# LN1 of chunk 1 in pairs with ScalarE square roots, row matmuls eight at a time in column groups, chunks 2 and 3 turned by DMA, and an interleaved head

## The chip, the cores and the metric

The kernel runs on the 8 cores of one Trainium2 chip; each core takes one sequence of the batch, and no core talks to another. The metric is the device time in microseconds (us) of the slowest core. Engines are named as in the profile: PE is TensorE's matmul, PEld its weight load, DVE is VectorE, ACT ScalarE, POOL GpSimd, SP SyncE (which here only issues DMAs).

## The reference, cut

x has shape (8, 2048, 1024). Two residual layers follow each other, each behind a layer norm (LN1, LN2):

```python
def _L0_attn_ref(x, w_qkva, gamma):      # D = 1024
    h = _rmsnorm(x, gamma)
    q, kv, a = split(einsum('bnd,ed->bne', h, w_qkva), 3)
    a = sigmoid(a)
    y = scan along n: y[n] = a[n] * y[n-1] + kv[n]
    return q * y

def _L0_ffn_ref(x, W1, b1, W2, b2, Wg, bg):   # E = 8 experts, H = 128
    gate = softmax(x @ Wg + bg)
    h = relu(einsum('bsd,edh->bseh', x, W1) + b1)
    y = einsum('bseh,eho->bseo', h, W2) + b2
    return einsum('bse,bseo->bso', gate, y)

x = x + _L0_attn_ref(_layernorm(x), ...)
x = x + _L0_ffn_ref(_layernorm(x), ...)
```

## The kernel before

**Tiling and stages.** A core's 2048 tokens are cut into 4 chunks of 512 (TC), a chunk into 4 tiles of 128 tokens (NT). D = 1024 is 8 blocks of 128 (KC). Each chunk c has a phase A (projections, scan, first residual) and a phase F (experts, second residual). TensorE's order is A(0), A(1), F(0), A(2), F(1), A(3), F(2), F(3). Weights stay in SBUF as bf16; matmuls have 128x128 weights and 512 moving columns.

**Phase A** (`phase_a`) has 8 groups j. A group has three projections of 8 matmuls each (L543, 24 in all): for a, for kv and for q. ScalarE takes the sigmoid of the first (L550), VectorE scans over the second (L556), keeps the carry (L561) and multiplies by the third (L565). The sum with x makes x2: on GpSimd (L579), in chunk 0 on VectorE (L575), where TensorE has turned x by four fp32 transposes (L571). After each projection stands a hook (j, 0), (j, 1) or (j, 2): other work that is emitted at that place of every engine's order. PSUM is a ring of five banks taken in that order.

**LN1** works token-major: two BATCH_NORM_STATS2 and one aggregate a tile (`ln1_bn`, L260 and L262), the reciprocal root by a bit trick and three Newton steps on VectorE (`ln1_small`, `newton`, L242 to L252), the bias (L269), one ScalarE normalization a tile into xn (`ln1_norm`, L275), then 32 TensorE transposes a chunk (`ln1_turn`, L287), each 8 of them evicted by two ScalarE operations that multiply by gamma (L293) into h, which phase A's matmuls read. For chunk 1 this stands in A(0): statistics at (4,2) and (5,2), `ln1_small` at (6,0) and (6,1), normalizations at (6,2) and (7,0), turns at (7,1) and (7,2). For chunks 2 and 3 it stands in F(0) and F(1): statistics after experts 0 to 3, `ln1_small` after experts 4 to 6, normalizations at ("h",7) and ("y",0), turns at ("y",3) to ("y",6).

**Rows.** LN2 and the gate need, for every token, the 8 gate products, the mean and the mean square of x2. `cs_step` casts x2[k] to bf16 (L346) and squares it (L347, buffer sqr). `rows_step` then does two matmuls for block k, with the weights wgx (gate and 1/D) and sele (1/D), 128 columns wide of which 10 are used, accumulated in one bank psR (L355, L357); it stands at (k+2, 0). `rows_out` copies the bank, `fwd_transposes` turns it, and `ln2_small` computes LN2 and the softmax on [128, 4, 10] small operands.

**Phase F** (`phase_f`) has 8 experts (8 matmuls L602 and one L606 each) and 8 output tiles (one matmul L623 and 8 L626 each). VectorE adds a tile to x2 (L629) and SP stores two tiles at a time (L634). After the stores SP issues the loads of x for the chunk after next (L218), each behind the store of the same place.

**Head.** Tokens of chunk 0 arrive tile by tile; for each tile `head_stats` (statistics, maximum, ScalarE square root), `head_norm` (reciprocal L410, bias L411, normalization) and `head_turn` (8 transposes L418) run, with matmuls on a zeroed tile between them (`idle_mm`, L401). The multiplications by gamma are shared by VectorE (L446) and ScalarE (L449).

Every engine runs its list in order (`Lane`); a wait blocks all that stands behind it on that engine. DMAs of SP and GpSimd are issued in the order of their lists.

## Time and profile before

| | |
|---|---|
| Median of 3 runs | 355.77 us (355.56 to 356.2) |
| Profiled execution | 356.42 us |
| Its span, slowest core (core 3) | 354.9 us |
| Spans of the 8 cores | 352.1 to 354.9 us |
| PE busy | 340.9 us, 96%, 1665 instructions |
| DVE busy | 183.0 us, 52% |
| ACT busy | 107.1 us, 30% |
| POOL busy | 47.0 us, 13% |

The span is from the first to the last instruction of a core; the execution's time has 1.5 us around it. Busy PE counts a matmul from its start to its modelled end, so matmuls that follow each other closely overlap in it: the chain in order of time tells better what each one costs. The granted clock is the share of TensorE's 2.4 GHz that it is given; 0.5 is the lower level, 1.2 GHz.

### The profile page before, as it was taken

What the parts mean: (1) busy time and instruction counts of PE and PEld (TensorE: products, weight loads), DVE (VectorE), ACT (ScalarE), POOL (GpSimd) and SP (SyncE); (2) the same over time, 40 slices, a digit from 0 to 9 for tenths busy, and PEclk for the clock granted to TensorE, in tenths of its full rate; (3) what the DMA queues carried; (4) which work ended last, traced back from release to release, by engine and by line L of the source; (5) the groups of instructions that cost most, each with busy time, mean ns of one, the idle gap of its engine ahead of it and who ended that gap; (6) DMA issues with size and microseconds to landing.
All of it is one profiled execution on the core that took longest, in us unless ns stands there. A gap on an engine that the chain in (4) does not pass through costs nothing.

```text
span 354.9 us, 5010 instructions; the slowest of 8 cores (352.1 to 354.9 us)
## 1 busy us (share of the span) xinstructions
PE 340.9 (96%) x1665; PEld 161.0 (45%) x1665; DVE 183.0 (52%) x416; ACT 107.1 (30%) x168; POOL 47.0 (13%) x61
## 2 busy tenths in 40 slices
PE   7599999789999999999999999999999999999995
PEld 3345454354444444454444444454444444444442
DVE  0825359622678369533468449423577335533332
ACT  2371313465225310543415310543425430200000
POOL 4750000011121210000212120000221210000000
PEclk9789999969999999999999999999999999999999
DMA  7999999999930300078840300176200300064033
GB/s 163 170 151 165 224 221 169 218 181 171 208 128 1 122 0 0 2 166 249 125 171 3 116 3 3 42 167 206 59 2 1 119 2 0 22 173 164 0 120 118
DMA packets 10393, 38.39 MB, mean 108 GB/s; under 512 B 1592, under 2 KB 1880, under 8 KB 9344
## 3 DMA queue, kind: packets, MB, share of 16 engines
q0 software_dynamic: 3200, 14.70, 23.2%
q1 hardware_dynamic: 7168, 23.38, 23.0%
q8 instruction: 14, 0.23, 0.3%
q14 instruction: 11, 0.09, 0.1%
HBM read 40.15 MB, written 8.42 MB: 137 GB/s over the span
## 4 chain that ended last, share of the span: by engine, by line
PE 90%; DVE 3%; DMA 2%; ACT 2%; issue 1%; DVEq 0%; SPq 0%; ACTq 0%
PE ps L543 45%; PE ps L626 16%; PE ps L602 16%; DMA xtok<-xt 2%; PE ps L357 2%; PE ps L623 2%; PE ps L606 2%; PE ps L355 2%; PE ps L287 2%; DVE bst L260 1%; ACT xn L275 1%; PE ps L514 1%; PE ps L401 1%; PE ps L418 1%; PE ps L571 1%
## 5 line engine op out<-in xcount | busy, mean ns | idle before, releaser
L543 PE MATMUL ps<-pb,wq 128*128 128x512 bf16 x768 | 175.8, 382 | 1.0 <-DVE pb L446 0.6
L543 PEld LDWEIGHTS ps<-pb,wq 128*128 128x128 bf16 x768 | 75.2, 98 | 88.9 <-issue 4.9
L602 PE MATMUL ps<-pb,w 128*128 128x512 bf16 x256 | 60.5, 379 | 0.0
L626 PE MATMUL ps<-h1g,w 128*128 128x512 bf16 x256 | 60.5, 379 | 0.0
L579 POOL TENSOR_TENSOR xb<-xb,sc 128x512 f32<-128x512 f32 x24 | 30.4, 1266 | 185.1 <-DVE sc L565 129.9
L556 DVE TENSOR_TENSOR_SCAN sc<-asig,carry,ps 128x512 f32<-128x512 f32 x24 | 30.7, 1280 | 46.2 <-PE ps L543 36.3
L550 ACT ACTIVATE asig<-ps 128x512 f32<-128x512 f32 x32 | 19.1, 596 | 92.5 <-PE ps L543 70.1
L629 DVE TENSOR_TENSOR xb<-ps,xb 128x512 f32<-128x512 f32 x32 | 22.1, 691 | 42.3 <-PE ps L626 42.3
L602 PEld LDWEIGHTS ps<-pb,w 128*128 128x128 bf16 x256 | 25.0, 98 | 30.0
L626 PEld LDWEIGHTS ps<-h1g,w 128*128 128x128 bf16 x256 | 25.1, 98 | 29.1
L608 DVE SCALAR_TENSOR_TENSOR h1g<-ps,grep 128x512 bf16<-128x512 f32 x32 | 21.9, 685 | 18.7 <-PE ps L606 18.4
L565 DVE TENSOR_TENSOR sc<-ps,sc 128x512 f32<-128x512 f32 x32 | 22.1, 692 | 12.0 <-PE ps L543 11.4
L275 ACT ACTIVATE xn<-xtok,nb,r 128x1024 bf16<-128x1024 f32 x12 | 14.1, 1232 | 38.3 <-DVE nb L269 37.8
L346 ACT ACTIVATE pb<-xb 128x512 bf16<-128x512 f32 x32 | 20.0, 624 | 4.4 <-POOL xb L579 4.4
L293 ACT ACTIVATE pb<-ps,gam 128x512 bf16<-128x512 bf16 x24 | 15.0, 684 | 17.6 <-PE ps L287 17.6
L347 ACT ACTIVATE sqr<-xb 128x512 bf16<-128x512 f32 x32 | 19.8, 619 | 0.0
L260 DVE BATCH_NORM_STATS2 bst<-xtok 128x6 f32<-128x512 f32 x24 | 15.4, 682 | 7.6 <-DMA xtok<-xt 7.6
L556 DVE TENSOR_TENSOR_SCAN sc<-asig,ps 128x512 f32<-128x512 f32 x8 | 9.8, 1220 | 15.4 <-PE ps L543 13.8
L401 PE MATMUL ps<-grep 128*128 128x512 bf16 x41 | 13.3, 486 | 1.9 <-DVE grep L187 1.9
L357 PE MATMUL ps<-sqr,sele 128*128 128x512 bf16 x32 | 12.1, 379 | 0.1
L355 PE MATMUL ps<-pb,wgx 128*128 128x512 bf16 x32 | 12.2, 381 | 0.0
L606 PE MATMUL ps<-gro,w1b 128*128 128x512 bf16 x32 | 12.1, 379 | 0.0
(98 smaller groups left out, 187.0 us busy)
## 6 DMA issues: line engine op xcount, KB each, us to landing
xtok<-xt SPq DMA_DIRECT2D x12, 512.0 KB, 10.9
outd<-xb SPq DMA_DIRECT2D x12, 512.0 KB, 4.3
wq<-wqd POOLq DMA_DIRECT2D x7, 768.0 KB, 25.9
grep<-gscr SPq DMA_DIRECT2D x4, 1024.0 KB, 5.9
xb<-xd SPq DMA_DIRECT2D x8, 512.0 KB, 6.0
w<-xt POOLq DMA_DIRECT2D x4, 512.0 KB, 31.6
xb<-xd POOLq DMA_DIRECT2D x4, 512.0 KB, 51.1
w<-w1d POOLq DMA_DIRECT2D x2, 1024.0 KB, 56.9
```

The source lines that it names most:

```text
L346: t1 = ACT.do(lambda e: e.activation(xbf_of[c][:, k, :], src, AF.Copy), C[c]["x2"][k], prior)
L347: t2 = ACT.do(lambda e: e.activation(sqr[b][:], src, AF.Square), C[c]["x2"][k], sq_free[b])
L355: PE.do(lambda e: e.matmul(psR[bank][:], wgx[:, k, :], xbf_of[c][:, k, :], start=(k == 0), stop=False), t1, psR_free[bank] if k == 0 else ...
L357: t = PE.do(lambda e: e.matmul(psR[bank][:], sele[:], sqr[b][:], start=False, stop=(k == KC - 1)), t2, ms["sele"])
L543: mm[i] = PE.do(lambda e, k=k: e.matmul(ps[banks[i]][:], wq[:, j, i, k, :], hbc[:, k, :], start=(k == 0), stop=(k == KC - 1)), h[k] if j = ...
L556: sn = DVE.do(lambda e: e.tensor_tensor_scan(sc[s][:], asig[asl][:], ps[bk][:], init, ALU.mult, ALU.add), sg, mm[1], sc_free[s], st["carry ...
L565: at = DVE.do(lambda e: e.tensor_tensor(sc[s][:], ps[bq][:], sc[s][:], ALU.mult), mm[2], cy)
L579: x2 = POOL.do(lambda e: e.tensor_tensor(xc[:, j, :], xc[:, j, :], sc[s][:], ALU.add), at, x_t[c][j])
L602: PE.do(lambda e, k=k: e.matmul(ps[b][:], w1[:, e_, k, :], xbf_of[c][:, k, :], start=(k == 0), stop=False), C[c]["xbf"][k] if e_ == 0 else ...
L608: mt = DVE.do(lambda e: e.scalar_tensor_tensor(h1g[:, e_, :], ps[b][:], 0.0, grep[:, e_, :], ALU.max, ALU.mult), t, C[c]["gi"], st["h1g"])
L626: t = PE.do(lambda e, e_=e_: e.matmul(ps[b][:], w2[:, d, e_, :], h1g[:, e_, :], start=False, stop=(e_ == E - 1)), C[c]["h1g"][e_], w2_t[d ...
L629: o = DVE.do(lambda e: e.tensor_tensor(xc[:, d, :], ps[b][:], xc[:, d, :], ALU.add), t, C[c]["cs"][d][1], C[c]["cs"][d][2])
```

## The change

In words:

- **Rows.** wgx and sele have 32 columns instead of 128. `rows_step` runs at k = 3 and k = 7 only, and does the eight matmuls of four blocks in a row, each into one of four groups of 32 partitions of psR; `ln2_small` adds the four groups by a tensor_reduce in place of the copy. sqr has four buffers instead of three.
- **LN1 of chunk 1.** Statistics of two tiles, maximum, ScalarE square root, reciprocal and bias, then the two normalizations: at (4,2), (5,0), (5,1) for tiles 0 and 1 and at (5,2), (6,0), (6,1) for tiles 2 and 3. The turns move to (6,2), (6,2), (7,0) and (7,1).
- **Chunks 2 and 3.** The transposes by TensorE and their evictions are replaced by four transposing DMAs from SP at ("y",1), [128 x 1024] bf16 each, SBUF to SBUF, and by 8 VectorE multiplications by gamma in place at ("y",5) and ("y",6). Each of these waits for all four DMAs.
- **Head.** Of the statistics of tile i+1, the first half stands before the reciprocal of tile i and the second half behind its bias.

```diff
-        wgx = sb("wgx", [128, KC, 128], BF16)
+        wgx = sb("wgx", [128, KC, 32], BF16)
-        sele = sb("sele", [128, 128], BF16)
+        sele = sb("sele", [128, 32], BF16)
-        NSQ = 3
+        NSQ = 4
+        sd1 = sb("sd1", [128, NT], F32)
...
-        def ln1_bn(c, i):
-            for h in range(2):
+        def ln1_bn(c, i, halves=(0, 1)):
+            for h in halves:
...
+        def ln1_turn_dma(c, i):
+
+            t = SP.dma(lambda e: e.dma_start(out=h_of[c][:, :, i * 128:(i + 1) * 128], in_=xn[:, i, :],
+                                             transpose=True),
+                       turn_ch[i], C[c]["xn"][i], C[c - 1]["pe_q"])
+            xn_free[i] = t
+            C[c].setdefault("turned", []).append(t)
+
+        def ln1_gamma(c, k):
+            C[c]["h"][k] = DVE.do(lambda e: e.tensor_scalar_mul(h_of[c][:, k, :], h_of[c][:, k, :], gam[:, k:k + 1]),
+                                  gam_t, *C[c]["turned"])
...
-            t0 = DVE.do(lambda e: e.tensor_copy(tmi[:], psT[:].rearrange("p (t m) -> p t m", m=128)[:, :, 0:10]),
-                        psT_tok)
+            t0 = DVE.do(lambda e: e.tensor_reduce(
+                tmi[:], psT[:].rearrange("p (t g m) -> p t m g", g=4, m=32)[:, :, 0:10, :], AX.X, ALU.add), psT_tok)
...
             bank = c % 2
-            b, t1, t2 = C[c]["cs"][k]
-            PE.do(lambda e: e.matmul(psR[bank][:], wgx[:, k, :], xbf_of[c][:, k, :], start=(k == 0), stop=False),
-                  t1, psR_free[bank] if k == 0 else None, wg_t, tick=False)
-            t = PE.do(lambda e: e.matmul(psR[bank][:], sele[:], sqr[b][:], start=False, stop=(k == KC - 1)),
-                      t2, ms["sele"])
-            sq_free[b] = t
+            for kk in range(k - 3, k + 1):
+                n = 2 * (kk % 2)
+                b, t1, t2 = C[c]["cs"][kk]
+                for w, src, tok in ((wgx[:, kk, :], xbf_of[c][:, kk, :], t1), (sele[:], sqr[b][:], t2)):
+                    t = PE.do(lambda e, n=n, kk=kk, w=w, src=src: e.matmul(
+                        psR[bank][32 * n:32 * n + 32, :], w, src, start=(kk < 2), stop=(kk > KC - 3)),
+                        tok, psR_free[bank] if k == 3 else None, wg_t, ms["sele"])
+                    n += 1
+                sq_free[b] = t
...
-        def head_stats(i):
-            ln1_bn(0, i)
-            t = DVE.do(lambda e: e.tensor_scalar_max(va[:, i:i + 1], mv[:, i, 1:2], 9.765625e-33), C[0]["bn"][i])
-            C[0].setdefault("sd", {})[i] = ACT.do(lambda e: e.activation(vv[:, i:i + 1], va[:, i:i + 1], AF.Sqrt), t, wt)
+        def quick_sd(c, lo, hi):
+
+            t = DVE.do(lambda e: e.tensor_scalar_max(va[:, lo:hi], mv[:, lo:hi, 1], 9.765625e-33),
+                       C[c]["bn"][hi - 1], C[0]["sd"] if c else None)
+            return t
+
+        def quick_sqrt(c, lo, hi, t):
+            C[c]["sd"] = ACT.do(lambda e: e.activation(sd1[:, lo:hi], va[:, lo:hi], AF.Sqrt), t, wt)
+
+        def quick_r(c, lo, hi):
+            t = DVE.do(lambda e: e.reciprocal(r1[:, lo:hi], sd1[:, lo:hi]), C[c]["sd"],
+                       C[c - 1]["xn"][NT - 1] if c else None)
+            C[c]["r1"] = DVE.do(lambda e: e.scalar_tensor_tensor(nb1[:, lo:hi], mv[:, lo:hi, 0], -1.0, r1[:, lo:hi],
+                                                                 ALU.mult, ALU.mult), t)
...
         head_stats(0)
-        head_stats(1)
+        head_stats(1, (0,))
         head_norm(0)
         head_turn(0)
         idle_mm(3)
-        head_stats(2)
+        head_stats(1, (1,))
+        head_stats(2, (0,))
         head_norm(1)
...
             for k in range(KC - 1):
                 add(hooks, (k + 1, 2), lambda k=k: cs_step(c, k))
-                add(hooks, (k + 2, 0) if k < KC - 2 else (k + 1, 2), lambda k=k: rows_step(c, k))
+                if k == 3:
+                    add(hooks, (k + 2, 0), lambda k=k: rows_step(c, k))
...
-        for n in range(NT):
-            add(hk, (4 + n // 2, 2), lambda n=n: ln1_bn(1, n))
-        slices(hk, lambda: ln1_small(1), [(6, 0), (6, 0), (6, 1)])
-        for i in range(NT):
-            add(hk, (6, 2) if i < 2 else (7, 0), lambda i=i: ln1_norm(1, i))
+        quick = {}
+        for lo, j in ((0, 4), (2, 5)):
+            add(hk, (j, 2), lambda lo=lo: (ln1_bn(1, lo), ln1_bn(1, lo + 1), quick.update({lo: quick_sd(1, lo, lo + 2)})))
+            add(hk, (j + 1, 0), lambda lo=lo: (quick_sqrt(1, lo, lo + 2, quick[lo]), quick_r(1, lo, lo + 2)))
+            add(hk, (j + 1, 1), lambda lo=lo: (ln1_norm(1, lo), ln1_norm(1, lo + 1)))
         add(hk, (5, 0), lambda: gate.update(t=gate_sums()))
-        for kp, p in enumerate([(7, 1), (7, 1), (7, 2), (7, 2)]):
+        for kp, p in enumerate([(6, 2), (6, 2), (7, 0), (7, 1)]):
             add(hk, p, lambda kp=kp: ln1_turn(1, kp))
...
-            for kp in range(4):
-                add(hooks, ("y", kp + 3), lambda kp=kp: ln1_turn(c, kp))
+            for n in range(NT):
+                add(hooks, ("y", 1), lambda n=n: ln1_turn_dma(c, n))
+            for k in range(KC):
+                add(hooks, ("y", 5 + k // 4), lambda k=k: ln1_gamma(c, k))
```

## Rows read from the trace of the kernel before

**Rows 1.** The page, part 1: busy us of each engine, share, instructions.

```profile
PE 340.9 (96%) x1665; PEld 161.0 (45%) x1665; DVE 183.0 (52%) x416; ACT 107.1 (30%) x168; POOL 47.0 (13%) x61
```

**Rows 2.** The page, part 4: the chain that ended last, share by line.

```profile
PE ps L543 45%; PE ps L626 16%; PE ps L602 16%; DMA xtok<-xt 2%; PE ps L357 2%; PE ps L623 2%; PE ps L606 2%; PE ps L355 2%; PE ps L287 2%; DVE bst L260 1%; ACT xn L275 1%; PE ps L514 1%; PE ps L401 1%; PE ps L418 1%; PE ps L571 1%
```

**Rows 3.** Groups of instructions: busy us, mean ns of one, idle before and releaser.

```profile
L543 PE MATMUL ps<-pb,wq 128*128 128x512 bf16 x768 | 175.8, 382 | 1.0 <-DVE pb L446 0.6 <-ACT pb L293 0.4
...
L556 DVE TENSOR_TENSOR_SCAN sc<-asig,ps 128x512 f32<-128x512 f32 x8 | 9.8, 1220 | 15.4 <-PE ps L543 13.8 <-ACT asig L550 1.6
...
L324 ACT ACT_TABLE_LOAD x4 | 5.1, 1283 | 17.9 <-DVE s L322 17.9
L260 DVE BATCH_NORM_STATS2 bst<-w 128x6 f32<-128x512 f32 x8 | 5.1, 676 | 0.0
...
L355 PEld LDWEIGHTS ps<-pb,wgx 128*128 128x128 bf16 x32 | 3.2, 99 | 3.9 <-issue 0.3
...
L446 DVE TENSOR_SCALAR pb<-ps,gam 128x512 bf16<-128x512 bf16 x4 | 1.7, 478 | 3.0 <-PE ps L418 3.0
```

**Rows 4.** The chain in order of time, four pieces: start us, us, what.

```profile
87.48 0.22 PE ps L355
87.70 0.21 PE ps L357
...
87.91 3.45 PE ps L543 x16
...
153.20 0.45 PE ps L287 x8
```

**Rows 5.** Timeline, 50 to 76 us: start, us, instructions [idle before <-releaser].

```profile
53.09 1.27 DVE L260 BATCH_NORM_STATS2 bst<-w 128x6 f32<-128x512 f32 x2
...
62.52 0.17 DVE L266 TENSOR_SCALAR va<-mv 128x4 f32<-128x4 f32 x1
...
65.48 0.16 DVE L252 SCALAR_TENSOR_TENSOR r<-bb,rr 128x4 f32<-128x4 f32 x1
...
67.24 0.69 DVE L565 TENSOR_TENSOR sc<-ps,sc 128x512 f32<-128x512 f32 x1
...
70.05 2.36 ACT L275 ACTIVATE xn<-w,nb,r 128x1024 bf16<-128x1024 f32 x2
...
72.56 1.54 PE L287 MATMUL ps<-identb,xn 128*128 128x128 bf16 x13 [0.86 <-ACT xn L275]
```

**Rows 6.** Busy by stretch, 70 to 80 us: each engine, PEclk, DMA share, GB/s.

```profile
70.00:75.00 5.00, 2.74 (x18) 1.91 (x18) 1.37 (x2) 4.07 (x6) 1.07 (x2) 0.65 0.98 166
75.00:80.00 5.00, 5.00 (x31) 2.96 (x30) 1.38 (x2) 2.44 (x6) 0.00 (x0) 0.67 1.00 196
```

**Rows 7.** Timeline, phase F of chunk 0, output tiles, and the next phase A.

```profile
145.50 4.63 ACT L275 ACTIVATE xn<-xtok,nb,r 128x1024 bf16<-128x1024 f32 x4 [19.88 <-DVE nb L269]
...
150.18 4.22 SPq L634 DMA_DIRECT2D outd<-xb  x2
...
158.08 0.69 DVE L629 TENSOR_TENSOR xb<-ps,xb 128x512 f32<-128x512 f32 x1 [1.70 <-PE ps L626]
...
162.59 7.07 PE L543 MATMUL ps<-pb,wq 128*128 128x512 bf16 x32
```

**Rows 8.** The page, part 6, DMA issues: count, KB each, median us to landing.

```profile
outd<-xb SPq DMA_DIRECT2D x12, 512.0 KB, 4.3
...
grep<-gscr SPq DMA_DIRECT2D x4, 1024.0 KB, 5.9
...
outd<-xb SPq DMA_DIRECT2D x8, 256.0 KB, 2.4
```

**Rows 9.** Timeline, the head.

```profile
13.53 1.24 ACT L275 ACTIVATE xn<-xtok,nb,r 128x1024 bf16<-128x1024 f32 x1 [0.18 <-DVE nb L411]
...
20.82 0.61 PE L418 MATMUL ps<-identb,xn 128*128 128x128 bf16 x8
...
22.01 2.28 PE L543 MATMUL ps<-pb,wq 128*128 128x512 bf16 x8 [0.59 <-DVE pb L446]
```

More of the change, by code:

```diff
@@ L256, in newton @@
             yield t
-        def ln1_bn(c, i):
-            for h in range(2):
+        def ln1_bn(c, i, halves=(0, 1)):
+            for h in halves:
                 t = DVE.do(lambda e, h=h: e.bn_stats(
                     bst[:, i, h, :], tok_of[c][:, i, h * TC:(h + 1) * TC]), xt_t[c][i])
-            C[c]["bn"][i] = DVE.do(lambda e: e.bn_aggr(mv[:, i, :], bst[:, i, :, :].rearrange("p a b -> p (a b)")), t)
+            if 1 in halves:
+                C[c]["bn"][i] = DVE.do(lambda e: e.bn_aggr(mv[:, i, :], bst[:, i, :, :].rearrange("p a b -> p (a b)")), t)
         def ln1_small(c):
@@ L373, in fwd_transposes @@
             C[c]["fwd"] = t
+        turn_ch = [chan(f"d_turn{i}") for i in range(NT)]
         bounce_ch = {n: chan(f"d_b{n}") for n in ("go", "gi")}
@@ L402, in idle_mm, with head_stats @@
                       ms["junk"], tick=False)
-        def head_stats(i):
-            ln1_bn(0, i)
-            t = DVE.do(lambda e: e.tensor_scalar_max(va[:, i:i + 1], mv[:, i, 1:2], 9.765625e-33), C[0]["bn"][i])
-            C[0].setdefault("sd", {})[i] = ACT.do(lambda e: e.activation(vv[:, i:i + 1], va[:, i:i + 1], AF.Sqrt), t, wt)
+        def quick_sd(c, lo, hi):
[9 more added lines that the diff above has]
+                                                                 ALU.mult, ALU.mult), t)
+        def head_stats(i, halves=(0, 1)):
+            ln1_bn(0, i, halves)
+            if 1 in halves:
+                quick_sqrt(0, i, i + 1, quick_sd(0, i, i + 1))
         def head_norm(i):
-            t = DVE.do(lambda e: e.reciprocal(r1[:, i:i + 1], vv[:, i:i + 1]), C[0]["sd"][i])
-            C[0]["r1"] = DVE.do(lambda e: e.scalar_tensor_tensor(nb1[:, i:i + 1], mv[:, i, 0:1], -1.0, r1[:, i:i + 1],
-                                                                 ALU.mult, ALU.mult), t)
+            quick_r(0, i, i + 1)
             ln1_norm(0, i)
@@ L435, in build_program @@
         idle_mm(3)
-        head_stats(3)
+        head_stats(2, (1,))
+        head_stats(3, (0,))
         head_norm(2)
@@ L439, in build_program @@
         idle_mm(3)
+        head_stats(3, (1,))
         head_norm(3)
```

## The prediction

> **What bounds the kernel now.** I read the page's busy time first: TensorE is busy 340.9 of 354.9 us [rows 1]. Then the chain that ended last, by line: nearly all of it is matmuls, L543, L626 and L602 [rows 2]. The chain in order of time shows what one costs: sixteen 512-column matmuls in 3.45 us, 0.216 us each, the row matmuls L355 and L357 0.22 and 0.21 us, eight 128-column transposes 0.45 us [rows 4]. One matmul alone lasts 0.38 us from start to end [rows 3]; the 0.16 us above 0.216 is latency, hidden while the next one streams. From 84 us to the last matmul TensorE has no gap worth the name. So there each matmul taken away is worth its 0.216 us, and work on other engines is free as long as it is not late. TensorE waits in two places only: in the head before 22.0 us [rows 9], and at the end of phase A of chunk 0, where the transposes of chunk 1 stand before xn is ready [rows 5]. In that place the granted clock is 0.65 and 0.67 over two stretches of 5 us [rows 6]: the lower level, 1.2 GHz, for a good part of them, after some 4 us of mostly idle TensorE.
>
> **Row matmuls.** Before: 64 x 0.216 = 13.8 us, all on the path. After: 8 steps of 8 matmuls, each with 32 weight columns, the four of one round in four column groups. No row of before shows column groups. If four of them stream together and nothing else is lost, a step is two rounds, 0.43 us, 3.5 us in all. If they do not overlap and the array also empties on entry and on exit, a step is 8 x 0.216 + 2 x 0.16 = 2.05 us, 16.4 us in all. I take 0.95 us: two rounds (0.43), the latency exposed twice (0.33) and two weight loads of 0.1 us that nothing covers. I lie near the low end because the four write disjoint partitions of psR and load disjoint columns, so nothing in the operands orders them. Sum 7.6 us, gain 6.2 (10.3 to a loss of 2.6). The waits don't move: step k=3 stays at (5,0) and k=7 where it was, sqr has a fourth buffer, and tensor_reduce over 160 elements in place of a copy of 40 on VectorE costs some 0.1 us, in an LN2 chain that has slack.
>
> The Trainium skill, "TensorE: Matmul & The Clock Gate" (Part 3), gives 2.38x for three column tiles and 3.07x for four row tiles; by 3.07x a round would be 0.28 us. "TensorEngine Tiling (Array Packing)" (Key Properties) says that a change of tiling mode drains the array: an estimate from both is 2 x 0.28 + 0.33 = 0.89 us a step. No row here shows either.
>
> **Chunks 2 and 3 turned by DMA.** This removes 64 transposes: 8 blocks x 0.45 = 3.6 us of TensorE [rows 4], and 16 evictions on ScalarE that nobody waits for. It adds 4 DMAs of 256 KB a chunk on SP's queue at ("y",1), and 8 multiplications by gamma on VectorE at ("y",5) and ("y",6), in place, which wait for all four DMAs. Timing by chunk 2 [rows 7]: xn is ready at 150.1, the store ahead of them in the queue is issued at 150.2, so they start at 150.5. The next phase A starts at 162.6, and without the transposes at 160.8. Each price is from issue to landing: between 5.9 us for 1 MB in one DMA (landing 156.4) and four stores of 256 KB one after another, 4 x 2.4 (landing 160.1) [rows 8]; below that it cannot be, above it can, since the transposing form is in no row. I take 158.5, because the 512 KB store ahead uses the same engines for some 2 us first. The multiplications: up to 0.48 us each by L446, which reads PSUM [rows 3]; from SBUF I take 0.2 to 0.4. VectorE is free for them at 157.9, after the sum at L629 that in before starts at 158.1. The first four then end by 159.5 to 160.1, the sum of y6 follows, and the last four come between 161 and 163, while TensorE wants them one by one from 161.7 to 162.3. So 0 to 1 us of stall a chunk; I take 0.5. Behind a waiting multiplication stand the sums of y6 and y7, whose banks TensorE wants only in the second and third projection of group 0. Behind the DMAs on SP stand the stores and the xd loads of the next chunk but one, first read by GpSimd some 8 us later; that delay is hidden. Net gain 3.6 - 1.0 = 2.6 us.
>
> **LN1 of chunk 1.** Removed: the Newton chain, 11 dependent small operations 0.27 us apart from 62.5 to 65.5 [rows 5]. Added: two ScalarE square roots between sigmoids, each with a table load of 1.28 us in front and one behind [rows 3]; and VectorE waits for each root at the reciprocal, with the scan of the group queued behind it. The whole chain must be followed. Group 5 comes 1.3 us earlier (three single row pairs not yet done) and 0.5 earlier by the head: statistics start near 51.5 in place of 53.1. Two tiles 3.0 (two halves of 0.68 and 0.2 each, less overlap), maximum 0.2, table load and root 1.7, reciprocal and bias 0.5, gate sum 0.15, scan and carry 1.4, product 0.7, x2 0.7, statistics of tiles 2 and 3 3.0, maximum 0.2, load and root 1.7, reciprocal and bias 0.5, two normalizations 2.4: in sum 16.2, end at 67.7. With what ScalarE has queued between (cs_step, sigmoid with its load) I take 68.2, where before it is 72.4 [rows 5]. But the first two turns now stand at (6,2) instead of (7,1), in TensorE's order, which gets there near 62.9. So TensorE waits there 5.2 us, against some 4.4 before, and drops to the lower clock again. From 68.2 it has 14 transposes, three projections, 16 more transposes and four fp32 transposes before chunk 1: 0.8 + 5.2 + 0.9 + 0.44 = 7.3 us at full clock, plus 3.0 lost at the lower one (dense work from 72.5 to 78.5 lost as much): 78.5. Before it is at that point at 79.95, two waits of 0.2 for evictions included, with 7 row pairs done where after owes one step of 0.95 against one pair of 0.43. The gain up to there is 1.45 - 0.5 = 0.9 us, where the row matmuls of chunk 0 (1.55) and the head (0.5) alone would give 2.05. The rearranged LN1 thus costs 1.15 us (from a gain of 1 to a loss of 4 if a second stretch at the low clock follows).
>
> **Head.** Normalization 0 starts at 13.53 [rows 9], behind the whole statistics of tile 1; now behind half of them, 1 us earlier. Every tile still takes VectorE the same 2.2 us, and the last normalization waits on ScalarE behind the third: 0.2 to 0.8 us earlier in all, I take 0.5.
>
> **Sum.** -6.2 - 2.6 + 1.15 - 0.5 = -8.15 us. The profiled execution took 356.42 us (span 354.9 and 1.5 around it): 348.3. The median of the runs is 0.65 lower: 347.6 us. The forecast's own range is 344 to 351.
>
> **Rivals.** (1) The column groups don't overlap: rows lose 2.6 instead of gaining 6.2: 356.4 us. For it: no row shows overlap; against it: the operands are disjoint. 0.10. (2) The slower side: the transposing DMAs are slow, and phase A of chunks 2 and 3 stands. If each takes 4.3 us as a store of 512 KB does to land [rows 8], the last lands at 167.7, TensorE waits from 160.8 to 167.9, so the clock falls as at 72 us [rows 6] and 5 x 0.35 + 5 x 0.33 = 3.4 more are lost: 10.5 a chunk, 347.6 - 1 + 21.0 = 367.6 us. It turns the sum to a loss (4.6 a chunk) from 3.7 us per DMA, from 2.9 if the clock falls too. For it: the form is unseen, and the destination is written in 256-byte pieces; against it: the engines are only partly busy then. 0.14. (3) The same, mild (2.5 to 3 us each, no clock drop): 350 to 355, 0.10. (4) The weight loads of a step are not hidden, since all four groups use the same rows: 8 x (0.38 + 0.1) = 3.8 us a step, 30.4 in place of 13.8, so 355.8 + 16.6 - 1.95 = 370.4 us, 0.03. (5) LN1 of chunk 1 costs 4 more: 351.6, 0.05. The forecast keeps 0.58.
>
> The Trainium skill, "TensorE: Matmul & The Clock Gate" (Part 3), says that a weight load overlaps running matmuls only in another row group, or into the background buffer; its first half is rival 4. In this trace loads do run beside matmuls of the same rows (16 matmuls at 0.216 each [rows 4]), so I give it little.
>
> **Chances.** Faster takes the forecast, rivals 3 and 5 and a sliver of 1; slower takes 2, 4 and most of 1. Within 0.2% is about what a measurement of this kernel can't tell from no change. Faster 0.75, same 0.05, slower 0.20. The range 344.0 to 356.5 leaves out rivals 2 and 4 and 0.03 at the low end, 0.2 in all.
>
> **What would show it.** Row steps: eight row matmuls starting within some 0.5 us, the step under 1 us in the chain; near 2 us is rival 1. DMA: the multiplications by gamma start at once after the sum of y5 and no L543 matmul of phase A waits for them; a wait for the transposing DMA on VectorE and a low clock near 160 and 238 us is rivals 2 and 3. LN1: TensorE waits for xn near 63 to 68, four more table loads on ScalarE. The prediction fails above all if four transposing DMAs in a row take over 2.3 us each, or if the switch of column groups costs more than the exposed latency.

## The result, and the profile after

The changed kernel takes 343.5 us (343.23 to 343.84, 4 runs) against 355.73 (355.56 to 356.2, 4 runs): a ratio of 0.9655 [0.9638, 0.9671]. It is 12.2 us faster where 8.15 were forecast, and lies 0.5 us below the low end of the range (344.0). Its profiled execution took 343.28 us, with a span of 341.7. In one execution each of e3_ln1_only (418.97 us), e4_head_only (413.67) and e10_turns_split (368.15) the cores of one die had a mean granted clock of 0.81 to 0.92 and were slow; these three are left out of all medians and differences below.

The page of after, its span, part 1, and part 4 by line (the line numbers have moved: L543, L602 and L626 of [rows 2] are L578, L637 and L661; the row matmuls L355 and L357 are both L373; the turns L287 are L289):

```profile
span 341.7 us, 4873 instructions; the slowest of 8 cores (340.3 to 341.7 us)
...
PE 326.7 (96%) x1601; PEld 150.8 (44%) x1601; DVE 186.0 (54%) x425; ACT 102.9 (30%) x158; POOL 46.3 (14%) x61
...
PE ps L578 48%; PE ps L637 16%; PE ps L661 16%; DMA xtok<-xt 2%; PE ps L658 2%; PE ps L641 2%; DVE bst L261 2%; PE ps L373 2%; ACT xn L277 1%; PE ps L549 1%; PE ps L606 1%; PE ps L289 1%; PE ps L399 1%; PE ps L387 1%; ACT L430 0%
```

TensorE is still 96% busy, but for 326.7 us in place of 340.9 [rows 1], with 64 matmuls fewer. They are 64 of the 96 turns; the 64 row matmuls are still there. In the chain both row lines of before (2% each) have become one of 2%.

**The row step.** Timeline of TensorE in after at the first step that falls into phase A of chunk 1 (it does the last four blocks of chunk 0), with the projections behind it (start, us, instructions):

```profile
83.79 0.39 PE L373 MATMUL ps<-pb,wgx 128*32 128x512 bf16 x1
83.79 0.39 PE L373 MATMUL ps<-sqr,sele 128*32 128x512 bf16 x1
...
83.80 0.39 PE L373 MATMUL ps<-sqr,sele 128*32 128x512 bf16 x1
84.01 0.38 PE L373 MATMUL ps<-pb,wgx 128*32 128x512 bf16 x1
...
84.02 0.38 PE L373 MATMUL ps<-sqr,sele 128*32 128x512 bf16 x1
84.34 3.63 PE L578 MATMUL ps<-pb,wq 128*128 128x512 bf16 x16
```

Four matmuls start within 0.01 us of each other, and the next four 0.22 us later. The chain of after in order of time gives the step, and what stands behind it:

```profile
83.86 0.55 PE ps L373 x8
84.40 3.56 PE ps L578 x16
...
105.67 0.86 PE ps L373 x8
```

The sixteen projections behind a step take 3.56 us, against 3.45 in [rows 4]. So a step costs 0.55 + 0.11 = 0.66 us: two rounds of 0.216 (0.43), and 0.22 for both changes of the array's shape (0.65 below, from the unrounded parts). Five of the eight steps cost that. The steps at (5,0) of chunks 1, 2 and 3 cost 0.97, 0.90 and 1.09 us, because their last matmul waits for the square of the fourth block on ScalarE. Timeline of after, the step at (5,0) of chunk 1:

```profile
105.40 0.61 ACT L361 ACTIVATE sqr<-xb 128x512 bf16<-128x512 f32 x1
...
106.15 0.38 PE L373 MATMUL ps<-sqr,sele 128*32 128x512 bf16 x1
```

The first of the eight matmuls started at 105.60, so the last comes 0.55 us behind it where 0.24 is usual. All eight steps together cost 6.2 us. In before the 64 row matmuls cost 13.8 and 0.6 more, since four of the 32 pairs (near 116, 198, 271 and 277 us) wait for their square too: 14.4. The part is thus worth 8.2 us in these two traces.

**The turn by DMA.** Timeline of after over phase F of chunk 0, which answers to [rows 7] (SPq is the queue on which the DMAs are issued):

```profile
139.97 4.63 ACT L277 ACTIVATE xn<-xtok,nb,r 128x1024 bf16<-128x1024 f32 x4 [19.02 <-DVE nb L271]
...
145.13 5.77 SPq L306 DMA_TRANSPOSE pb<-xn  x4
...
152.86 1.14 DVE L313 TENSOR_SCALAR pb<-pb,gam 128x512 bf16<-128x512 bf16 x4 [0.53 <-DMA pb<-xn]
...
154.52 1.14 DVE L313 TENSOR_SCALAR pb<-pb,gam 128x512 bf16<-128x512 bf16 x4
155.26 7.07 PE L578 MATMUL ps<-pb,wq 128*128 128x512 bf16 x32
```

VectorE waits 0.53 us for the DMAs, then multiplies by gamma in 0.29 us each; phase A runs its 32 matmuls in 7.07 us, as long as in before. TensorE doesn't wait. The line of the DMAs in the trace says how long each was on the way:

```profile
L306 SPq DMA_TRANSPOSE pb<-xn x8: 1256/1377/1681, 145.1 to 224.8; - x8
...
DMA to landing us min/median/max: 3.1/3.4/4.1
```

**LN1 of chunk 1.** Timeline of after, which answers to [rows 5]:

```profile
50.26 1.28 DVE L261 BATCH_NORM_STATS2 bst<-w 128x6 f32<-128x512 f32 x2
...
62.19 1.28 ACT L430 ACT_TABLE_LOAD   x1 [1.05 <-DVE va L425]
63.79 0.17 DVE L433 RECIPROCAL r<-sd 128x2 f32<-128x2 f32 x1 [1.68 <-ACT sd L430]
64.32 2.37 ACT L277 ACTIVATE xn<-w,nb,r 128x1024 bf16<-128x1024 f32 x2 [0.63 <-DVE nb L435]
65.70 0.27 PE L289 MATMUL ps<-identb,xn 128*128 128x128 bf16 x1 [4.39 <-ACT xn L277]
66.83 1.55 PE L289 MATMUL ps<-identb,xn 128*128 128x128 bf16 x13 [0.87 <-ACT xn L277]
```

Windows of 5 us of after (busy time and count of PE, PEld, DVE, ACT and POOL, then PEclk, DMA share, GB/s), which answer to [rows 6]:

```profile
65.00:70.00 5.00, 3.43 (x19) 2.20 (x20) 1.92 (x4) 5.00 (x8) 1.06 (x2) 0.56 1.00 170
70.00:75.00 5.00, 5.00 (x31) 2.78 (x30) 0.55 (x1) 3.16 (x6) 0.00 (x0) 0.76 0.98 197
```

The chain of statistics, root, reciprocal and normalization ends at 66.7 us instead of 72.4. TensorE waits for it 4.39 + 0.87 = 5.26 us, from 61.3 us on, and the granted clock falls as before: 0.56 and 0.76 in the two windows, 1.00 in the next. At half speed for a part of a window, that costs 5 x 0.44 + 5 x 0.24 = 3.4 us of full speed, as much as the 0.65 and 0.67 of [rows 6]. The first matmul of chunk 1 starts at 76.79, in before at 79.55.

**Head.** Timeline of after, first tile and first projection, which answer to [rows 9]:

```profile
8.66 1.29 DVE L261 BATCH_NORM_STATS2 bst<-xtok 128x6 f32<-128x512 f32 x2 [6.89 <-DMA xtok<-xt]
...
20.47 3.80 PE L578 MATMUL ps<-pb,wq 128*128 128x512 bf16 x15 [0.58 <-DVE pb L481]
```

From the first statistics to the first projection are 11.81 us, in before 12.63. The order of VectorE's work is only half of that. Windows over the head, before and then e4_head_only (the head alone changed):

```profile
15.00:20.00 5.00, 5.00 (x30) 2.92 (x30) 2.62 (x11) 3.76 (x5) 5.00 (x12) 0.50 1.07 135
15.00:20.00 5.00, 2.70 (x26) 1.57 (x27) 2.40 (x10) 3.27 (x5) 5.00 (x11) 1.00 1.05 152
```

In before TensorE waits 3.64 us for the first xn, and the granted clock of the next window is 0.50; in after it waits 1.21 us, and there, as in e4_head_only, the clock of the profiled core stays at 1.00. Three cores of before, which lose less to the clock, need 12.22 us from the first statistics to the first projection, the other five 12.57 to 12.96; in after all eight need 11.81 or 11.82. So the interleaving is worth 0.4 us by itself, and the other 0.4 on the profiled core is the clock, which the prediction did not count in the head.

The first tile also arrived 0.72 us earlier in this execution, which is no effect of the change (over all cores of the profiled executions it arrives between 7.9 and 9.6 us): it explains most of why the two spans differ by 13.2 us and the medians by 12.2.

**Where the time came from**, by the first matmul of each phase (A projections, F MLP; number of the chunk):

| first matmul of | before, us | after, us | gained by then |
|---|---|---|---|
| A(0) | 22.01 | 20.47 | 1.5 |
| A(1) | 79.55 | 76.79 | 2.8 |
| F(0) | 129.72 | 124.18 | 5.5 |
| A(2) | 162.59 | 155.26 | 7.3 |
| F(1) | 208.45 | 199.12 | 9.3 |
| A(3) | 241.31 | 230.21 | 11.1 |
| F(2) | 287.51 | 274.26 | 13.2 |
| end | 354.9 | 341.7 | 13.2 |

It comes evenly: 1.8 us in each phase F in which the transposes stood (5.5 to 7.3, 9.3 to 11.1), 2.0 to 2.7 in each of the three phases A that follow chunk 0, with two row steps each, and nothing once these are over.

### The profile page after: what moved, and what is told of

The parts are those of the page before. It is cut to its first block, busy times and chain, and to the rows that moved or that the text cites. A ratio compares the mean times of both kernels' runs of the same rounds, so it can differ in the third digit from the quotient of the medians.

```text
span 341.7 us, 4873 instructions; the slowest of 8 cores (340.3 to 341.7 us)
## 1 busy us (share of the span) xinstructions
PE 326.7 (96%) x1601; PEld 150.8 (44%) x1601; DVE 186.0 (54%) x425; ACT 102.9 (30%) x158; POOL 46.3 (14%) x61
## 4 chain that ended last, share of the span: by engine, by line
PE 90%; DVE 3%; DMA 2%; ACT 2%; issue 1%; DVEq 0%; SPq 0%; ACTq 0%
PE ps L578 48%; PE ps L637 16%; PE ps L661 16%; DMA xtok<-xt 2%; PE ps L658 2%; PE ps L641 2%; DVE bst L261 2%; PE ps L373 2%; ACT xn L277 1%; PE ps L549 1%; PE ps L606 1%; PE ps L289 1%; PE ps L399 1%; PE ps L387 1%; ACT L430 0%
## 5 line engine op out<-in xcount | busy, mean ns | idle before, releaser
L578 PE MATMUL ps<-pb,wq 128*128 128x512 bf16 x768 | 172.4, 382 | 0.6 <-DVE pb L481 0.6
L578 PEld LDWEIGHTS ps<-pb,wq 128*128 128x128 bf16 x768 | 74.9, 98 | 89.1 <-issue 5.4
L637 PE MATMUL ps<-pb,w 128*128 128x512 bf16 x256 | 60.5, 379 | 0.0
L661 PE MATMUL ps<-h1g,w 128*128 128x512 bf16 x256 | 60.5, 379 | 0.0
L661 PEld LDWEIGHTS ps<-h1g,w 128*128 128x128 bf16 x256 | 25.1, 98 | 30.1
L637 PEld LDWEIGHTS ps<-pb,w 128*128 128x128 bf16 x256 | 24.9, 98 | 30.2 <-issue 0.4
L420 PE MATMUL ps<-grep 128*128 128x512 bf16 x41 | 12.3, 460 | 1.9 <-DVE grep L188 1.9
L658 PE MATMUL ps<-gro,b2p 128*128 128x512 bf16 x32 | 12.1, 379 | 0.0
L289 PE MATMUL ps<-identb,xn 128*128 128x128 bf16 x32 | 3.7, 280 | 5.3 <-ACT xn L277 5.3
```

The costliest lines, as they stand in the source:

```text
L578: mm[i] = PE.do(lambda e, k=k: e.matmul(ps[banks[i]][:], wq[:, j, i, k, :], hbc[:, k, :], start=(k == 0), stop=(k == KC - 1)), h[k] if j = ...
L637: PE.do(lambda e, k=k: e.matmul(ps[b][:], w1[:, e_, k, :], xbf_of[c][:, k, :], start=(k == 0), stop=False), C[c]["xbf"][k] if e_ == 0 else ...
L661: t = PE.do(lambda e, e_=e_: e.matmul(ps[b][:], w2[:, d, e_, :], h1g[:, e_, :], start=False, stop=(e_ == E - 1)), C[c]["h1g"][e_], w2_t[d ...
```

## The experiments

My theory: column groups stream together, so the rows are the largest part; the DMAs land in time by a small margin; and LN1 of chunk 1, as rearranged, is worth little or nothing, since TensorE now comes to its wait earlier. The rivals: the gain comes from bunching or from the narrow loads and not from column groups; LN1 and the head carry it.

**Each part alone, put into the kernel before.**

Rows only:

```diff
-        wgx = sb("wgx", [128, KC, 128], BF16)
+        wgx = sb("wgx", [128, KC, 32], BF16)
...
+            for kk in range(k - 3, k + 1):
+                n = 2 * (kk % 2)
...
+                        psR[bank][32 * n:32 * n + 32, :], w, src, start=(kk < 2), stop=(kk > KC - 3)),
```

> The kernel before with the row matmuls alone changed (32 columns, column groups, eight at a time). Theory A, read off the two traces: a step takes 0.55 us, so the rows cost 4.4 us instead of 13.8; some 0.8 of the gain is lost in the wait of TensorE for xn of chunk 1, which ends with VectorE's chain: 8.6 us faster than before, near 347.1. Theory B, the prediction's price of 0.95 us a step, with the rest of the gain from other parts: 6.2 us faster or a little less, near 349.5.

Measured: 348.76 us, ratio 0.9795 [0.9779, 0.9811], 7.1 us faster. It lies between the two expectations. The steps cost 6.4 us in this run's trace (five of 0.65, and 0.97, 0.89 and 1.25 at (5,0)) against 14.4 in before, so the part is worth 8.0. What is lost of it lies ahead of chunk 1: xn is ready only 0.8 us earlier than in [rows 5], although three pairs are gone, TensorE's waits there sum to 4.45 us in place of 3.73, and the clock falls there just as well. Windows of 5 us in this run:

```profile
65.00:70.00 5.00, 2.08 (x10) 0.75 (x8) 3.16 (x6) 3.48 (x4) 0.00 (x0) 1.00 1.03 179
70.00:75.00 5.00, 3.48 (x19) 2.21 (x20) 0.92 (x2) 4.07 (x7) 1.07 (x2) 0.50 0.99 163
75.00:80.00 5.00, 4.82 (x32) 2.57 (x29) 1.38 (x2) 3.22 (x6) 0.00 (x0) 0.82 0.99 215
```

In those 15 us TensorE is busy for 10.4: with less work in front of it, it waits for VectorE's chain.

Turn by DMA only:

```diff
-            for kp in range(4):
-                add(hooks, ("y", kp + 3), lambda kp=kp: ln1_turn(c, kp))
+            for n in range(NT):
+                add(hooks, ("y", 1), lambda n=n: ln1_turn_dma(c, n))
+            for k in range(KC):
+                add(hooks, ("y", 5 + k // 4), lambda k=k: ln1_gamma(c, k))
```

> The kernel before with chunks 2 and 3 alone turned by DMA. Theory A: nobody waits for the DMAs, the whole 8 x 0.45 us of transposes is gained: 3.6 us faster, 352.1. Theory B, as predicted: 0.5 us of stall a chunk, 2.6 us faster, 353.1. If the DMAs disturb the stores and loads around them enough to be felt: under 2 us faster.

Measured: 352.4 us, ratio 0.99 [0.9887, 0.9914], 3.5 us faster: the 3.6 us of 64 transposes, with nothing given back.

LN1 of chunk 1 only:

```diff
-        slices(hk, lambda: ln1_small(1), [(6, 0), (6, 0), (6, 1)])
...
+            add(hk, (j + 1, 0), lambda lo=lo: (quick_sqrt(1, lo, lo + 2, quick[lo]), quick_r(1, lo, lo + 2)))
+            add(hk, (j + 1, 1), lambda lo=lo: (ln1_norm(1, lo), ln1_norm(1, lo + 1)))
...
-        for kp, p in enumerate([(7, 1), (7, 1), (7, 2), (7, 2)]):
+        for kp, p in enumerate([(6, 2), (6, 2), (7, 0), (7, 1)]):
```

> The kernel before with LN1 of chunk 1 alone changed (pairs, ScalarE square root, turns at (6,2) to (7,1)). Theory A: the chain ends some 4 us earlier but TensorE waits in it as long as before, because the turns stand earlier in its order, and drops to 1.2 GHz as before: 0 to 1.2 us slower than before, 355.8 to 356.9. Theory B: the earlier end of the chain is worth time by itself: 2 to 4 us faster, 352 to 354.

Measured: 354.57 us, ratio 0.9962 [0.9949, 0.9976], 1.3 us faster, which neither theory had. TensorE's timeline in this run:

```profile
60.74 0.38 PE L356 MATMUL ps<-pb,wgx 128*128 128x512 bf16 x1 [1.76 <-ACT pb L347]
...
67.59 0.22 PE L288 MATMUL ps<-identb,xn 128*128 128x128 bf16 x1 [1.95 <-ACT xn L276]
68.72 1.10 PE L288 MATMUL ps<-identb,xn 128*128 128x128 bf16 x13 [0.91 <-ACT xn L276]
```

There is a wait that I hadn't seen: a row matmul waits 1.76 us for a copy on ScalarE (L347) that stands behind the two normalizations and a table load. It splits the idle time in two. And xn is ready at 68.6 us. The waits sum to 4.62 us, 0.9 more than in before, but the clock falls less than in [rows 6]:

```profile
65.00:70.00 5.00, 2.13 (x22) 1.62 (x21) 3.03 (x6) 4.36 (x7) 0.87 (x2) 0.92 1.01 184
70.00:75.00 5.00, 5.00 (x24) 2.24 (x23) 0.00 (x0) 3.81 (x7) 0.20 (x1) 0.73 0.97 160
```

0.92 and 0.73 cost 5 x 0.08 + 5 x 0.27 = 1.7 us of full speed, where [rows 6] cost 3.4. And the two waits of 0.20 us for evictions behind chunk 1's first projections are gone, for which TensorE's starts come 0.36 us late each. Together: 0.9 - 1.7 - 0.7 = -1.5 us, near the 1.3 measured. So Theory A was right on the wait and wrong on the clock.

Head only:

```diff
-        head_stats(1)
+        head_stats(1, (0,))
...
+        head_stats(1, (1,))
+        head_stats(2, (0,))
```

> The kernel before with the head alone interleaved. Theory A: the first projection of chunk 0 starts 0.8 us earlier after the arrival of the first tile (the trace: 12.63 us before, 11.81 after) and all of it stays in the end: 0.8 us faster, 354.9. Theory B: the gain is swallowed by the wait for xn of chunk 1 or by a weight load that has not landed: under 0.3 us.

Measured: 354.96 us, ratio 0.9972 [0.9962, 0.9983], 0.9 us faster. The four parts alone sum to 7.1 + 3.5 + 1.3 + 0.9 = 12.8 us, and together they give 12.2: nearly additive.

**Is it the column groups?** First the changed kernel with its steps of eight, but 128 columns wide:

```diff
-        wgx = sb("wgx", [128, KC, 32], BF16)
+        wgx = sb("wgx", [128, KC, 128], BF16)
...
-                        psR[bank][32 * n:32 * n + 32, :], w, src, start=(kk < 2), stop=(kk > KC - 3)),
+                        psR[bank][:], w, src, start=(kk == 0 and n % 2 == 0), stop=(kk == KC - 1 and n % 2 == 1)),
```

> The changed kernel with the eight row matmuls of a step still in a row, but 128 columns wide and all into the whole of psR, as before. It tells the column groups from the bunching. Theory A (the column groups run beside each other, bunching alone gains nothing): a step is 8 x 0.216 = 1.73 us instead of 0.55, 8 x 1.18 = 9.4 us more TensorE work, up to 1 of it inside the wait for xn: 8.4 to 9.4 us slower than the changed kernel, 352 to 353. Theory B (bunching itself saves): under 6 us slower, below 349.5.

Measured: 349.8 us, ratio 0.9835 [0.9813, 0.9856], 6.3 us slower than the changed kernel. Its chain in order of time:

```profile
84.50 1.73 PE ps L373 x8
86.22 3.45 PE ps L578 x16
```

A step of eight takes 1.73 = 8 x 0.216 us, and the sixteen matmuls behind it 3.45. So bunching alone gives nothing, and there is no change of shape to pay. The column groups save 1.73 - 0.65 = 1.08 us in a step whose squares are in time. All eight steps cost 13.8 us here and 6.2 in the changed kernel: 7.6 saved. Of this 1.0 stays in the wait for xn, which is 4.22 us here against 5.26, and 6.6 are left, near the 6.3 measured. Theory A's cause holds, its size doesn't: it took 0.55 us for every step. That narrow loads alone would save something was not run, but leaves no room: with 128 columns a row matmul already costs the bare 0.216 us.

Then the column groups in pairs, at the places of before:

```diff
-            for kk in range(k - 3, k + 1):
+            for kk in (k,):
...
-                if k == 3:
-                    add(hooks, (k + 2, 0), lambda k=k: rows_step(c, k))
+                add(hooks, (k + 2, 0) if k < KC - 2 else (k + 1, 2), lambda k=k: rows_step(c, k))
```

> The changed kernel with the row matmuls in column groups but two at a time, at the 32 places of before, so that the array changes between 128 and 32 columns four times as often. A step of eight takes 0.55 us, two rounds of 0.216 and 0.12 for the two changes. Theory A (a change costs 0.06): a pair takes 0.216 + 0.12 = 0.34, 32 of them 10.8 us against 4.4: 5.5 to 6.4 us slower than the changed kernel, 349 to 350. Theory B, the drain as the prediction priced it (0.33 + 0.2 per step): a pair takes 0.75, more than the 0.43 of before: 352 to 363.

Measured: 351.08 us, ratio 0.9874 [0.9842, 0.9906], 7.6 us slower than the changed kernel. The chain in order of time:

```profile
96.65 0.32 PE ps L373 x2
96.98 5.29 PE ps L578 x24
```

24 projections behind a pair take 5.29 us, where 24 x 0.216 is 5.18. The pair thus costs 0.32 + 0.11 = 0.43 us, exactly what two matmuls of 128 columns cost in [rows 4]: one round, and 0.22 for going in and out. So the price of the two changes of shape is 0.22 us in both, in steps of two and of eight, and it eats the whole gain of a pair. Neither theory had it: they took 0.34 and 0.75 us for a pair. The 32 pairs cost some 14.8 us (several wait for their square), 8.6 more than the steps of the changed kernel; of this 0.7 stays in the waits ahead of chunk 1 (4.53 us against 5.26). Column groups pay only where several rounds share one entry and one exit.

**How much margin have the DMAs?** The changed kernel with the four transposing DMAs issued behind the fifth output tile of phase F instead of the second. In the trace that is 3.7 us later (148.87 against 145.13, where they wait for xn). It also puts them behind a load of x in SyncE's queue (issued at 148.31), which in after comes behind them:

```diff
-                add(hooks, ("y", 1), lambda n=n: ln1_turn_dma(c, n))
+                add(hooks, ("y", 4), lambda n=n: ln1_turn_dma(c, n))
```

> The changed kernel with the four transposing DMAs of chunks 2 and 3 issued at (y,4) instead of (y,1), 5.8 us later. In the trace of the changed kernel the first DMA is issued at 145.1 and the last lands near 152.8, 7.7 us later; TensorE wants the first block at 155.4. Theory A (they are hidden only as long as they start early; the deadline is as predicted): issued from 151.0, the last lands at 158.6, TensorE waits from 155.4 to 159.0, 3.5 us a chunk, and more if the clock falls: 7 us slower if it does not, up to 14 if it does, 350 to 357.5. Theory B (some slack elsewhere takes it up): under 2 us slower.

Measured: 356.68 us (355.52 to 357.57), ratio 1.0024 [1.0009, 1.0039]: 13.2 us slower than the changed kernel, and 0.2% slower than before. Its timeline:

```profile
148.87 8.37 SPq L306 DMA_TRANSPOSE pb<-xn  x4
...
159.32 1.14 DVE L313 TENSOR_SCALAR pb<-pb,gam 128x512 bf16<-128x512 bf16 x4 [7.63 <-DMA pb<-xn]
159.82 5.52 PE L578 MATMUL ps<-pb,wq 128*128 128x512 bf16 x18 [5.04 <-DVE pb L313]
```

The window behind that wait:

```profile
160.00:165.00 5.00, 5.00 (x18) 1.87 (x18) 2.71 (x8) 1.63 (x3) 0.00 (x0) 0.72 0.71 214
```

This is rival 2 step by step, made by lateness instead of by slow DMAs: VectorE stands at the multiplication, TensorE behind it for 5.04 us, then the clock is at 0.72 for a stretch (and 0.94 in the window before): 1.7 us lost. 5.04 + 1.7 = 6.7 us a chunk, and twice that is near the 13.2 measured. Of the four issues three take 1.3 to 1.5 us as in after, and the second 4.1; the first two DMAs land 6.9 and 6.2 us after their issue, the others 3.3. So the last lands at 159.2 in place of 152.8, 6.5 us later for an issue 3.7 later. The load ahead of them is the likely cause; no run separates it from the delay. In the changed kernel the mechanism isn't absent; it is missed by a margin. Here the first matmul starts 0.50 us after the multiplications begin; there that makes 153.36, and it is wanted at 155.26: 1.9 us. For the fifth, which needs the second four of them, it is 155.26 + 4 x 0.216 - (154.52 + 0.29) = 1.3 us.

**Where should TensorE wait in chunk 0?** In after it waits 5.26 us for xn at (6,2), with three projections still to come. The turns put back to where before has them, and a version in between:

```diff
-        for kp, p in enumerate([(6, 2), (6, 2), (7, 0), (7, 1)]):
+        for kp, p in enumerate([(7, 1), (7, 1), (7, 2), (7, 2)]):
```

> The changed kernel with the four turns of chunk 1 back at (7,1), (7,1), (7,2), (7,2). It tells what their place in TensorE's order costs. In the changed kernel TensorE waits 5.3 us for xn at (6,2) and drops to 1.2 GHz. Theory A: with two projections of group 7 ahead of the turns it waits some 2.2 us only and keeps 2.4 GHz; part of that is given back, since ScalarE's evictions now come last before chunk 1's first projection: 2 to 5 us faster than the changed kernel, 338.5 to 341.5. Theory B (the place does not matter, the chain ends when it ends): within 0.7 us.

Measured: 341.0 us, ratio 0.9586 [0.9566, 0.9606], 2.5 us faster than the changed kernel. TensorE's timeline:

```profile
67.24 1.40 PE L289 MATMUL ps<-identb,xn 128*128 128x128 bf16 x16 [1.86 <-DVE sc L600]
...
74.94 0.38 PE L578 MATMUL ps<-pb,wq 128*128 128x512 bf16 x1 [0.20 <-ACT pb L295]
```

One wait of 1.86 us (for the scan's product, not for xn) and three of 0.20 are left of 5.26. The clock did not hold on this core, as Theory A had it: 0.89 and 0.77 in the windows from 65 and 70 us, 1.7 us lost in place of 3.4. From the first projection to chunk 1 TensorE needs 52.29 us in place of 56.32; from there to the end it needs 1.5 more (266.38 against 264.92), of which the three late evictions are 1.1. The other version, turns at (7,0), (7,0), (7,1) and (7,2):

> The changed kernel with the turns of chunk 1 at (7,0), (7,0), (7,1), (7,2). One projection of group 7 stands ahead of the first two, and ScalarE's evictions are spread, where with all turns at (7,1) and (7,2) TensorE waited 0.2 us for each of the last ones. Theory A: TensorE waits about 3.7 us for xn, less than 5.3, and less for evictions: 1.5 to 3.5 us faster than the changed kernel, 340 to 342. Theory B (TensorE waits too long still and the clock falls all the same): within 1 us of the changed kernel.

Measured: 342.2 us, ratio 0.9614 [0.9598, 0.963], 1.3 us faster than the changed kernel. It waits 3.66 us in one piece, up to 66.33, again for the product. Between the two theories.

**What is the table load worth?** A square root of one element is put ahead of each real one, in ScalarE's order, so that the load no longer stands behind the statistics:

```diff
-            add(hk, (j + 1, 0), lambda lo=lo: (quick_sqrt(1, lo, lo + 2, quick[lo]), quick_r(1, lo, lo + 2)))
+            add(hk, (j + 1, 0), lambda lo=lo: (ACT.do(lambda e: e.activation(warm[:, 1:2], warm[:, 0:1], AF.Sqrt)), quick_sqrt(1, lo, lo + 2, quick[lo]), quick_r(1, lo, lo + 2)))
```

> The changed kernel with one more tiny square root on ScalarE at (5,0) and (6,0), ahead of the real one, so that the table load is done before the variance arrives. Theory A (the load of 1.28 us lies on the chain to xn): xn of chunk 1 is ready 2 us earlier or a little less (1.3 for the first root, 0.5 to 1.3 for the second), TensorE waits 3.3 us instead of 5.3 at (6,2) and has less of the low clock: 2 to 4 us faster than the changed kernel, 339.5 to 341.5. Theory B (something else than the load releases xn): under 0.5 us.

Measured: 340.93 us, ratio 0.9587 [0.9571, 0.9603], 2.6 us faster than the changed kernel. Its timeline, VectorE's wait for the root and TensorE's for xn:

```profile
62.69 0.17 DVE L433 RECIPROCAL r<-sd 128x2 f32<-128x2 f32 x1 [0.74 <-ACT sd L430]
...
64.60 0.22 PE L289 MATMUL ps<-identb,xn 128*128 128x128 bf16 x1 [1.70 <-ACT xn L277]
65.73 1.20 PE L289 MATMUL ps<-identb,xn 128*128 128x128 bf16 x13 [0.92 <-ACT xn L277]
```

VectorE waits 0.74 us for the second root in place of 1.68, and TensorE 2.62 us for xn in place of 5.26. The clock is 0.66 in one window and 1.00 in the next, 1.7 us lost in place of 3.4. From the first projection to chunk 1 the profiled core needs 53.15 us in place of 56.32, 3.2 less; that its first tile came 0.72 us later and its head took 0.3 longer hides part of it. That both the wait and the median are 2.6 us shorter is chance.

Both together (the extra root, and turns at (7,0), (7,0), (7,1), (7,2)):

> Both together: the early table load and the turns at (7,0), (7,0), (7,1), (7,2). Theory A: TensorE waits under 2.5 us for xn, the clock holds at 2.4 GHz, only evictions are left: 4.5 to 6.5 us faster than the changed kernel, 337 to 339. Theory B: no more than the better of the two alone.

Measured: 339.71 us, ratio 0.9549 [0.9535, 0.9564], 3.8 us faster than the changed kernel, but 0.7 short of what was expected. TensorE's timeline shows a wait ahead of group 6:

```profile
57.81 7.03 PE L578 MATMUL ps<-pb,wq 128*128 128x512 bf16 x24 [2.21 <-DVE xb L610]
```

The releaser named had long been done; what came last at 57.6 us was the landing of the weights of group 6 (issued at 17.4, 40.2 us on the way behind the tiles of chunk 1). On the profiled core of before they land at 57.2, when group 6 begins at 58.0; TensorE is now there at 55.6. The wait is not new: three other cores of before have it (0.16 to 0.58 us), six of after (0.31 to 2.01, where it only shortens the wait for xn) and seven here (0.53 to 2.21). So this load goes ahead of two tiles of x in GpSimd's queue:

```diff
+        load_wq(6)
...
-        load_wq(6)
```

> The kernel with the early table load and the split turns, and with the weights of group 6 loaded ahead of tokens 2 and 3 of chunk 1 in GpSimd's queue. There TensorE stood 2.21 us ahead of group 6 and the load of that group's weights lands at 57.6 us, 0.2 before it goes on (issue 17.4, 40.2 to landing). Theory A (that load is the wait, and the tokens, which landed at 52.7 for a first use at 57.5, have room): no wait ahead of group 6 and no low clock behind it, 1.5 to 3.5 us faster, 336.2 to 338.2. Theory B (the wait has another cause, or the tokens now come too late): no faster than 339.7, or slower with VectorE waiting for the tokens.

Measured: 338.95 us (338.77 to 339.12, 5 runs), ratio 0.9525 [0.9511, 0.9539]: 4.6 us faster than the changed kernel, the fastest version here, but 0.8 short of the 336.2 to 338.2 that Theory A gave. The wait is gone, and the windows have the full clock:

```profile
60.00:65.00 5.00, 3.73 (x20) 1.68 (x17) 3.64 (x10) 4.34 (x7) 0.00 (x0) 1.00 1.01 255
...
70.00:75.00 5.00, 4.22 (x28) 2.17 (x26) 1.38 (x2) 4.38 (x9) 0.00 (x0) 1.00 1.02 174
```

It gave 0.8 us, not the wait's 2.21. From the first projection to chunk 1 every core now takes 50.9 us. In e11_both the profiled core took 53.1, with that wait and 1.7 us lost to the clock, but the others took 50.9 to 52.0, and two of these ended almost as late (338.5 and 338.6 us), since their first tile came up to 0.9 us later. Taking the wait off brings the slowest core down by some 1.3 us in these traces. What is left is 1.10 us for a product at 64.95, 0.58 for another at 71.49, and 0.20 for an eviction.

## Why the prediction was right in kind and too small in size

The mechanism forecast was the one that ran: in each place the profile shows what the last part of the prediction asked for. Every size erred to the same side. By the prediction's own bookkeeping, from the steps measured:

| term | forecast | measured | off |
|---|---|---|---|
| rows | -6.2 (13.8 less 8 steps of 0.95) | -8.2 (14.4 less 6.2) | 2.0 |
| turn by DMA | -2.6 | -3.6 | 1.0 |
| head | -0.5 | -0.8 | 0.3 |
| LN1 of chunk 1 | +1.15 | +0.4 (what is left of -12.2) | 0.75 |

**Rows.** The failed term is "the latency exposed twice (0.33) and two weight loads of 0.1 us that nothing covers". I put four costs, 0.52 us, on top of the two rounds of 0.43; the runs show 0.22 us in all, in steps of eight and, the same, in pairs (e6_pairs). That alone would have been 2.4 us. Against it stands a second failure, "The waits don't move": at (5,0) of three chunks the last matmul of a step waits 0.25 to 0.44 us for its square, so that the steps cost 0.78 us on average and not 0.65. And before had 0.6 us of such waits that "64 x 0.216" left out. I had the lower bound, 0.43 a step, and left it for a value that no row was nearest to. The Trainium skill, "TensorEngine Tiling (Array Packing)" (Key Properties), has that a change of tiling mode drains the array. The runs bear it out as far as a change costs time, 0.22 us for both; the estimate of 0.89 us a step in the prediction was 0.24 above a step without waits. Rival 1 falls (1.73 a step in e5_wide8 is what no overlap looks like). Rival 4 falls too: four matmuls on the same rows start within 0.01 us of each other, so their loads are hidden. The Trainium skill, "TensorE: Matmul & The Clock Gate" (Part 3), allows an overlap in another row group or into the background buffer only. If that holds, it is the second that was at work here, which no row tells.

**Turn by DMA.** The 3.6 us were right, and the stall of 0.5 us a chunk was not there. The DMAs took 3.1 to 4.1 us each to land, 7.7 us for the four from first issue to last landing, where 8.0 was assumed (150.5 to 158.5); the multiplications 0.29 us. The step that failed is the time of the last four multiplications: "between 161 and 163" is 0.2 to 2.2 us behind the start of phase A at 160.8, and measured they run from 0.7 us before that start to 0.4 behind it (154.52 to 155.66 against 155.26), where TensorE wants the first of them 0.9 behind. Rival 2 was a real danger (e7_late4), at the right place: a wait of 5.04 us, and a low clock behind it that cost 1.7 us where the rival took 3.4. The rival's threshold, 3.7 us per DMA, stands against 7.7 / 4 = 1.9 measured. The Trainium skill, "Advanced Engine Details and Errata" (X-Bar Transpose (TRN2)), says that a transposing DMA is as fast as a regular one. Here a transposed 256 KB, within SBUF, lands in 3.4 us where a plain store of 256 KB to the output takes 2.4 [rows 8]; the two do not do the same, but nothing here shows them equally fast.

**LN1 of chunk 1.** The wait forecast, 5.2 us at (6,2), was 5.26, and from the end of the chain to chunk 1 I had 10.3 us where 76.79 - 66.7 = 10.1 were needed. The times of day were off: xn was ready at 66.7, not at 68.2, since the statistics started at 50.26 instead of 51.5. Of these 1.24 us, 0.72 are the tile's early arrival in this execution, and 0.3 the head. The traces give the part's price twice. As the remainder of 12.2 it is 0.4. And from the first projection to the first of chunk 1 TensorE needs 57.54 us in before and 56.32 in after, 1.2 less, where the rows in this stretch (seven pairs against one step) give 2.4: 1.2 lost; behind it before had two late evictions of 0.36 us each that after hasn't, and 0.4 are left. The prediction's 1.15 counted these two as 0.2 each, which is 0.3 of the 0.75 it is off; the rest isn't traced to one term. Alone the part gains 1.3 (e3_ln1_only), mainly because it loses half as much to the clock, and the rows alone give 7.1 of their 8.0: in front of TensorE's wait for xn, work taken off TensorE is worth nothing until the chain ends earlier. The sum holds either way (12.8 alone, 12.2 together). What I didn't see is that the place of the turns was the expensive choice, and not the rearrangement: with the turns at (7,1) it is 2.5 us better (e8_turn7), and with the table load taken out of the chain 2.6 (e9_pre). A wait is dear where the work that could fill it stands behind it in the same order.

**Head.** 0.8, at the upper one of its bounds of 0.2 and 0.8, but only half of it for the reason given: the rest is a clock that no longer falls there.

**The range.** The bounds of the terms were right, but the low end, 344.0, was set at 3.6 us below the forecast, where the stated bounds of the rows alone gave 4.1 and those of the stall and of LN1 another 3. The bounds were taken as if the terms could not all err to one side; here all four did.

## What to carry to other kernels

Matmuls that need few columns of weights are worth packing into column groups, if they are bunched: one entry and one exit, 0.22 us together, for the whole step; in pairs the gain is nil. If a bunched step waits for its newest operand, as three of eight did here, part of the gain goes. A transpose on a TensorE that sets the end can go to the DMA queue if the result is wanted some 8 us or more after the first issue (7.7 us from first issue to last landing here, for four DMAs of 256 KB), and better ahead of the next stage's loads than behind them. A wait of TensorE is best moved behind all independent work in its order, and a table load out of a chain by a dummy activation ahead of it; then look at which prefetch the earlier TensorE has caught up with, and on all cores, since the profiled one may be spared.
